# A graph layer and a routed feed-forward layer on one core: the gathers' index columns read in place

### What is the reference?

```python
# layer 1
h = relu(layernorm(x) @ Wp.T + bp)
agg = segment_sum(edge_weight[:, None] * (h ** 2)[src], dst)
x = x + h @ W1.T + b1 + sqrt(agg) @ W2.T + b2
# layer 2, xn = layernorm(x)
f = (xn @ W_gat).reshape(M, 4, 4)                 # heads, experts
e = leaky_relu((f * att_src).sum(-1)[src2] + (f * att_dst).sum(-1)[dst2], 0.2)
alpha = segment_softmax(e, dst2)
scores = layernorm(segment_sum(f[src2] * alpha, dst2) + b_gat).mean(heads)
out = sum over the top 2 experts ei of w[ei] * (gelu(xn @ W1[ei] + b1[ei]) @ W2[ei] + b2[ei])
x = x + out
```

### Which lines change?

Both gather runs are written out in full, without hardware loops, and each gather reads its index column in place from srcT or s_src; the copies to g_idx and f_idx are gone. The small spacer operation before each group or chunk stays, and now raises a semaphore on which the group or chunk two later waits. The branch on the chunk count stays around each chunk from the third on.

```diff
-            def gather_pair(p, h, first):
-
-                for s in range(2):
-                    if not first:
-                        pool.wait_ge(mm_done, 2 * p + s - 1)
-                        if s == 1:
-                            apart(pool, 4)
-                    if s == 0:
-                        pool.tensor_copy(g_idx[:, h, :], srcT[:, bass.ds(2 * p, 2), :].rearrange("p a j -> p (a j)")
-                                         ).then_inc(idx_cp, 1)
-                        pool.wait_ge(idx_cp, p + 1)
-                        apart(pool)
-                    for j in range(ET):
-                        pool.indirect_dma_start(out=g_ring[:, s, j, :], out_offset=None, in_=hp_tab,
-                                                in_offset=bass.IndirectOffsetOnAxis(
-                                                    ap=g_idx[:, h, s * ET + j:s * ET + j + 1], axis=0)
-                                                ).then_inc(gath[s], 16)
+            def gather_group(g):
+
+                s = g % 2
+                if g >= 2:
+                    pool.wait_ge(mm_done, g - 1)
+                    pool.wait_ge(gate_g, g - 1)
+                apart(pool, 4 * s).then_inc(gate_g, 1)
+                for j in range(ET):
+                    pool.indirect_dma_start(out=g_ring[:, s, j, :], out_offset=None, in_=hp_tab,
+                                            in_offset=bass.IndirectOffsetOnAxis(ap=srcT[:, g, j:j + 1], axis=0)
+                                            ).then_inc(gath[s], 16)
...
-            gather_pair(0, 0, True)
-            with pool.Fori(0, (GG // 2 - 2) // 2) as i:
-                for k in (1, 2):
-                    gather_pair(2 * i + k, k % 2, False)
-            gather_pair(GG // 2 - 1, 1, False)
+            for g in range(GG):
+                gather_group(g)
...
             def gather_chunk(c, s, n):
-                pool.tensor_copy(f_idx[:, s, :], s_src[:, bass.ds(c * CH, CH)]).then_inc(fidx_cp, 1)
-                pool.wait_ge(fidx_cp, c + 1)
-                apart(pool)
+                if c >= 2:
+                    pool.wait_ge(gate_f, c - 1)
+                apart(pool, 4 * s).then_inc(gate_f, 1)
                 for j in range(n):
                     pool.indirect_dma_start(out=rec_in[:, s, j, :], out_offset=None, in_=src_tab,
-                                            in_offset=bass.IndirectOffsetOnAxis(ap=f_idx[:, s, j:j + 1], axis=0)
+                                            in_offset=bass.IndirectOffsetOnAxis(ap=s_src[:, c * CH + j:c * CH + j + 1], axis=0)
                                             ).then_inc(fgath[s], 16)
 
+            pool.wait_ge(gate_g, GG)
             pool.wait_ge(tab_out, 32 * NG)
...
-            with pool.Fori(1, RC // 2) as i:
-                for s in range(2):
-                    gather_if(2 * i + s, s, PC)
-            gather_if(RC - 1, 0, PC)
-            gather_if(RC, 1, CH)
-            with pool.Fori(RC // 2 + 1, NCH // 2) as i:
-                for s in range(2):
-                    gather_if(2 * i + s, s, CH)
+            for c in range(2, NCH):
+                gather_if(c, c % 2, PC if c < RC else CH)
```

More of the change, by code:

```diff
@@ L242, in gnn_ffn @@
         far_cols = sb("far_cols", [P, 2, ET])
-        g_idx = sb("g_idx", [P, 2, 2 * ET], I32)
+        g_idx = sb("g_idx", [P, 1, ET], I32)
         s_src = sb("s_src", [P, FC], I32)
@@ L251, in gnn_ffn @@
         pen = sb("pen", [P, FC])
-        f_idx = sb("f_idx", [P, 2, CH], I32)
         first_idx = sb("first_idx", [P, 1], I32)
@@ L288, in gnn_ffn @@
                                                                 sem("far_mm"), sem("far_add"), sem("agg_done"))
-        idx_cp, oh_rdy, mm_done, add_done = sem("idx_cp"), sem("oh_rdy"), sem("mm_done"), sem("add_done")
+        oh_rdy, mm_done, add_done = sem("oh_rdy"), sem("mm_done"), sem("add_done")
         gath = [sem(f"gath{i}") for i in range(2)]
@@ L301, in gnn_ffn @@
         zero_rdy, zero_out, a_scat, a_in, af_in = sem("zero_rdy"), sem("zero_out"), sem("a_scat"), sem("a_in"), sem("af_in")
-        fidx_cp = sem("fidx_cp")
+        gate_g, gate_f = sem("gate_g"), sem("gate_f")
         feat_tp = sem("feat_tp")
@@ L324, in apart @@
             if eng.engine == nc.gpsimd.engine:
-                eng.tensor_tensor(scrap[:, to:to + 1], ones[:, 0:1], ones[:, 0:1], ALU.mult)
-            else:
-                eng.memset(scrap[:, 1:2], 0.0)
+                return eng.tensor_tensor(scrap[:, to:to + 1], ones[:, 0:1], ones[:, 0:1], ALU.mult)
+            return eng.memset(scrap[:, 1:2], 0.0)
         def after(eng, sem_, n):
```

### Where does the old version spend its time?

The page is one execution under the profiler, slowest core; times in us unless marked ns, Lnnn a source line. Parts: engine busy times, 40 slices in busy tenths (PEclk is TensorE's granted clock), DMA queues, the critical chain, the costliest instruction groups (busy, mean ns, idle before and its releaser), DMA issues.

```text
span 2445.0 us, 27536 instructions
## 1 busy us (share of the span) xinstructions
PE 1456.7 (60%) x8341; PEld 1081.8 (44%) x8341; DVE 1351.5 (55%) x3500; ACT 342.7 (14%) x503; POOL 1689.5 (69%) x1863
## 2 busy tenths in 40 slices
PE   4533433433345544333377699999999999996000
PEld 2322333333345444333355366666666666665000
DVE  8477566566888987522235524434433443343498
ACT  2200000000000000000034123232322333232000
POOL 1478777777777777777725777777777777777520
PEclk8756565565666666666589899999999999998555
DMA  8231111111222221122113322122222212222856
GB/s 222 60 91 44 47 48 45 48 49 44 59 54 54 62 51 48 44 52 51 49 41 85 111 52 57 23 50 57 57 57 50 57 24 49 57 57 58 247 210 216
DMA packets 141541, 173.39 MB, mean 71 GB/s; under 512 B 59551, under 2 KB 110441, under 8 KB 141348
## 3 DMA queue, kind: packets, MB, share of 16 engines
q0 software_dynamic: 52224, 63.96, 13.4%
q1 hardware_dynamic: 76327, 76.53, 10.1%
q10 hardware_dynamic: 12924, 32.09, 3.5%
HBM read 113.67 MB, written 59.31 MB: 71 GB/s over the span
## 4 chain that ended last, share of the span: by engine, by line
PE 50%; issue 21%; DVE 14%; POOL 10%; DMA 2%; DVEq 1%; SPq 1%; ACT 1%; POOLq 0%; ACTq 0%
PE ps L970 14%; PE ps L958 13%; PE ps L818 9%; POOL ring L483 7%; PE ps L947 4%; DVE big_x L1693 2%; POOL big_h L539 2%; DVE ring L1129 2%; DVE big_t L1202 2%; PE ps L972 2%; DVE big_t L1203 2%; PE ps L834 1%; PE ps L884 1%; PE ps L785 1%; PE ps L885 1%
## 5 line engine op out<-in xcount | busy, mean ns | idle before, releaser
L483 POOL DMA_INDIRECT ring<-hp_tab,g_idx x832 | 842.9, 1013 | 246.9 <-issue 233.2
L539 POOL DMA_INDIRECT big_h<-src_tab,f_idx x700 | 670.7, 958 | 218.6 <-issue 211.5
L818 PE MATMUL ps<-ring 128*128 128x128 f32 x1664 | 383.9, 424 | 704.0 <-issue 506.5
L818 PEld LDWEIGHTS ps<-ring 128*128 128x128 f32 x1664 | 358.6, 327 | 725.3 <-issue 684.9
L970 PE MATMUL ps<-big_x 128*128 128x256 f32 x1568 | 386.9, 390 | 0.6 <-ACT ring L714 0.6
L958 PE MATMUL ps<-big_t,big_x 128*128 (+2 forms) x832 | 351.9, 576 | 0.0
L970 PEld LDWEIGHTS ps<-big_x 128*128 128x128 f32 x1568 | 283.8, 190 | 59.4 <-issue 11.7
L1518 DVE TENSOR_TENSOR big_h<-big_h 128x640 f32<-128x640 f32 x25 | 20.7, 830 | 457.4 <-ACT big_h L670 457.4
L1129 DVE TENSOR_SCALAR ring<-iota_row,g_cols 128x128 f32<-128x128 f32 x832 | 227.0, 363 | 7.2 <-PE ps L785 3.4
L958 PEld LDWEIGHTS ps<-big_t,big_x 128*128 128x128 f32 x832 | 150.2, 191 | 168.3 <-issue 160.0
L1137 DVE TENSOR_TENSOR big_h<-big_h,ps 128x128 f32 x104 | 30.1, 289 | 285.8 <-PE ps L818 258.2
(11 more groups left out here) (326 smaller groups left out, 1457.6 us busy)
## 6 DMA issues: line engine op xcount, KB each, us to landing
y_tab<-ring ACTq DMA_DIRECT2D x12, 2048.0 KB
big_t<-y_tab SPq DMA_DIRECT2D x9, 2048.0 KB, 11.1
ring<-hp_tab,g_idx POOLq DMA_INDIRECT x832
big_h<-src_tab,f_idx POOLq DMA_INDIRECT x700
rec_tab<-big_h SPq DMA_DIRECT2D x25, 384.0 KB
big_x<-x SPq DMA_DIRECT2D x7, 896.0 KB, 12.0
x_tab<-big_x SPq DMA_DIRECT2D x7, 896.0 KB, 4.8
big_x<-x_tab SPq DMA_DIRECT2D x1, 6272.0 KB, 21.7
```

The lines of the kernel that those rows point to most:

```text
L483: pool.indirect_dma_start(out=g_ring[:, s, j, :], out_offset=None, in_=hp_tab, in_offset=bass.IndirectOffsetOnAxis(ap=g_idx[:, h, s * ET + ...
L539: pool.indirect_dma_start(out=rec_in[:, s, j, :], out_offset=None, in_=src_tab, in_offset=bass.IndirectOffsetOnAxis(ap=f_idx[:, s, j:j + 1 ...
L818: mm = nc.tensor.matmul(ps[:, s, 0:P], g_ring[:, s, j, :], oh_ring[:, s, j, :], start=(j == 0), stop=(j == ET - 1))
```

### How long did it take before?

| | |
|---|---|
| median of three runs | 2452.69 us (2449.32 to 2452.74) |
| profiled execution | 2446.78 us, span 2445.0 us |
| granted TensorE clock, mean | 0.767 |
| instructions in all | 27536 |
| POOL busy | 1689.5 us (69%), 1863 instructions |
| PE busy | 1456.7 us (60%) |
| VectorE (DVE) busy | 1351.5 us (55%) |

### What was predicted before the run?

POOL, issuing gathers one behind another, was taken to set the pace in both gather runs. Copies (17 and 9 us, making 26) plus loops (net 4 us) gave 30 us less, hence 2423 us, range 2400 to 2445 us.

### Faster or slower?

The kernel now needs 0.98% less time.

The changed kernel takes 2429.8 us (median of five, 2420.74 to 2432.24), the kernel before beside it 2452.69 us: a ratio of 0.9902 with a 95% interval of 0.9881 to 0.9924, that is 24 us less, between 19 and 29 (here and below a saving is the ratio applied to the time before; the medians themselves lie 22.9 us apart). The profiled execution took 2429.37 us, with a span of 2427.5 us against 2445.0 us. The execution profiled before, 2446.78 us, was faster than its median, so the two traces account for 17.5 us, not for all 24.

A forecast was written before the change was run, and what follows sets the result against it.

The forecast's parts named there:

- POOL sets the pace in both runs: Both gather runs: POOL issues 832 and 700 gathers, hardly ever waiting for another engine; time saved reaches the end nearly whole.
- 17 us from the first run's copies: First gather run: index copies go at 52 pair starts, saving 14 us, or 17 us with copies over 0.21 us.
- priced a pair start at 0.27 us: First gather run: 0.62 us from copy start to first gather, against about 0.35 us without copy; difference 0.27 us.
- 9 us from the second run's copies: Second gather run: index copies of 25 chunks go, saving 7 us, or 9 us with its slow copies.
- 4 us net from the loops' late code: Loops of both gather runs: gaps from code late after jumps partly go; branches and straight-code fetching remain; net 4 us.
- 25 us in such gaps: Both gather runs: issue time, against 0.30 us per gather, leaves some 9 and 16 us for late-code gaps.
- The rival outcome: Straight code of 1,532 gathers: some 48 late-fetch gaps of 1.5 us, 72 us, ending near 2474 us; chance of slower 0.10.

### Why was the prediction right, and where it was off?

The forecast was 30 us less, 2423 us; measured were 24 us less, and 20 us less when the comparison was made again. Direction and main mechanism were right, and two terms of the sum were not.

**The main cause.** In the first gather run POOL issues one gather behind another, with 0.30 us between two of them and only seven longer pauses, and the copy at the start of each of its 52 group pairs stood in that line. Taking only these copies off POOL, with the hardware loops kept, made the kernel 15 us faster (ratio 0.9939, interval 0.9920 to 0.9958); writing out the first run alone without copies made it 16 us faster (0.9934, 0.9921 to 0.9946); writing out both runs with the copies kept changed nothing (1.0006, 0.9997 to 1.0015). So the copies are the cause. That their time reached the end because they stood in a nearly unbroken line of gathers is the reading that fits the traces.

**POOL sets the pace in both runs: right.** The time from the last gather of the second run to the end stayed at 178 us in every trace, and the stretch between the runs at 131 us before and after (129 to 134.5 us in the other traces); the 15 us that the first run saved in the trace of the changed kernel came out at the end in full. The sign was to be seen in POOL's idle time before the change: 233.2 of 246.9 us in the first run waited for nothing but issue.

**17 us from the first run's copies: right in size.** The forecast priced a pair start at 0.27 us. From the end of one gather to the start of the second one behind it, a pair start took 1.93 us and a group start without copy 1.67 us. The stretch from first to last gather fell from 1135.8 to 1120.6 us. One part of the step was wrong without much harm: seven of the copies stood in front of a wait that is there anyway. After every 112 gathers that distance is 3.25 to 3.5 us in the first run, with a copy in it or without (3.41 us before and 3.31 us after, in the same place), so a copy there costs next to nothing. That 17 us came out well is also in part luck: the forecast left out both what the waits took back (2.0 us) and that the run's gathers took 5.5 to 6.9 us less in three of the four traces without copies in this run, and 1.6 us less in the fourth, for a reason that stays open.

**9 us from the second run's copies: mis-sized.** With the second run alone written out without copies, the kernel was 1.5 us faster (0.9994, interval 0.9985 to 1.0002). Its trace shows what went: 8.5 us of copies and gaps. It shows what came back: gathers that took 1.9 us longer in all, and 3.7 us in the waits after 112 gathers. All six of these waits had a copy in front of them; the first five together grew by 0.9 us, as the copy's time turned into waiting. The last wait grew from 2.12 to 4.87 us because POOL, being earlier, now reached it during a 2 MB store of expert outputs (DMA engines 87% busy at 345 GB/s, against 28% and 12 GB/s before). In all three profiles with the second run changed this wait took 4.5 to 5.5 us. With the first run alone changed, POOL came to it after the store had stopped moving data, and it took 1.67 us. The forecast charged the copies at their full price and did not look at what an earlier POOL would meet. The gathers of more than 1 us in this run lie beside VectorE's scans (31 of 31 before, 53 of 54 in the trace of the whole change); why there were more of them was not isolated.

**4 us net from the loops' late code: refuted.** The forecast took the gaps of some 1.8 us for code arriving late after a jump. Their places say otherwise: seven in the first run and six in the second, each after the first gather behind a multiple of 112 gathers counted from the start of the run, in every kernel, with loops or without. The loops turned after 32 and 56 gathers. With the loops written out and the copies kept, the time did not change (1.0006, 0.9997 to 1.0015). Nor were there 25 us in such gaps, as the forecast worked out from rows: they add up to 11.4 and 11.0 us, some 18.5 us above the usual 0.30 us each. The count could have been read from the trace of the kernel before: two such gaps and the number of gathers between them would have done. The rival outcome, straight code fetched late about once in 32 gathers, did not happen either: no further gaps came.

The two errors point the same way, and leave 26 + 4 - 7.5 - 4 = 18.5 us, near the 17.6 us that the two halves gave when changed one at a time (0.0066 and 0.0006 of 2444 us). That the whole change gave more, 20 and 24 us, this sum does not explain.

### What carries over to other kernels?

Where one engine issues a nearly unbroken line of gathers, a small instruction between two of them adds its duration and its gap to the line (0.26 us for a copy of 0.21 us here); take such copies off that engine, whether to an idle one or by reading the index columns in place. Writing out the loop is only the means: here it was worth nothing by itself. Before a gap is blamed on code or jumps, count the work between two of them, and before a saving is added up, look whether the removed instruction stood in front of a wait that stays, and what the earlier engine will run into.

### What did the runs show of the hardware that was not expected?

After every 112 indirect gathers of 128 rows POOL pauses, and 3.1 to 3.5 us pass in most cases from the end of the 112th gather to the start of the 114th, instead of 1.67 us. The pause does not depend on row size (512 bytes in the first run, 96 in the second), on loops or on copies in between. The count starts afresh with each run: 48 gathers of the first run and 50 other indirect DMAs came before the second, and its first pause came after 112 of its own all the same. When a 2 MB store filled the DMA engines, the pause took 5.9 to 6.9 us by the same measure and ended 0.6 to 2.5 us after the store had stopped moving data, so it may be a wait for transfers to be drained. The Trainium skill, "DMA: Bandwidth & Descriptors", section "SWDGE vs HWDGE vs iDMA", says that GpSimd computes the descriptors of its DMAs and appends them to rings, which the DMA engines drain. A pause at a fixed count, longer under a store, would fit a ring that is full; no run here shows the ring or changes its size, so this stays an inference, and the fresh start of the count is not explained by it.
